# Gated cross-attention with top-2 experts: the inverse root of the head norms moves from ScalarE and VectorE to one GpSimd power

## The chip, the cores and the metric

One Trainium2 chip, eight cores. Every core runs the same program on its own two of the 16 batches; the cores exchange nothing. The metric is the device time of one execution in microseconds, that of the slowest core.

## The reference, cut to what matters

```python
def _rmsnorm(x, gamma):
    inv = jax.lax.rsqrt(jnp.mean(x * x, axis=-1, keepdims=True) + 1e-06)
    return x * inv * gamma
# attention: x (16,128,128), ctx (16,77,128), 16 heads of 8
q = (layernorm(x) @ Wq) split in heads;  k, v = (ctx @ Wkv) split in heads
q, k = _rmsnorm(q, q_gamma), _rmsnorm(k, k_gamma)
out = softmax(q @ k.T / sqrt(8)) @ v        # per head
x = x + tanh(g_xattn) * (out @ Wproj)
# experts: 8 of them, 128 -> 512 -> 128, top 2 by softmax of the router
h = silu(xn @ W1[e] + b1[e]) * (xn @ W3[e] + b3[e])
x = x + tanh(g_ffn) * sum_e combine[e] * (h @ W2[e] + b2[e])
```

The change touches `inv` alone: the inverse square root of one number per token (or key) and head.

## The kernel before, in words

The program is written by hand for each engine: every engine has one list of instructions, run in the order in which it stands in the code, and semaphores hold an instruction until what it needs is there. Nothing plans the order; a wait on one engine holds up all that stands behind it there.

A core does its two batches (b = 0, 1) together. It has three stages.

1. **Projections and head norms.** SyncE loads `a_sb` (x and ctx turned, Wq, Wkv), `b_sb` (x by token, constants, small weights) and then the first three experts' weights `w_raw` (768 KB each). TensorE makes q, k and v in PSUM banks; ScalarE squares q and k (L336, L338); VectorE sums the squares by head into `ss`, 128x64: 32 columns for q (2 batches x 16 heads), 32 for k. At L482 it scales `ss` to the mean and adds eps, and signals `ss_done`. The helper `root` on ScalarE makes `lns = ln(ss)` (L327) and `rinv = exp(-0.5 lns)` (L329). VectorE refines `rinv` by one Newton step in three linked instructions (L491, L492, L494; `link` makes VectorE wait for the instruction's own end), having multiplied k by gamma meanwhile (L485, L487). Then it multiplies q (L498) and k (L502) by `rinv`, batch after batch.
2. **Attention.** Each 32-bit number goes through TensorE as a high part (rounded to fp32r) and a low part (the rest). For q and k these stand side by side in `q_st` and `k_st`: ScalarE writes the high part (L353, L355), GpSimd a copy of the number (L249, helper `same`), VectorE the low part (L509, L512). TensorE turns them (L770), PSUM goes back to SBUF as `qS` (ScalarE, L359) and `kS` (VectorE, L517), TensorE multiplies (L817) for the row maxima (VectorE, L522), then for the scores, and so on through softmax, values, projection and the second layernorm.
3. **Experts.** Sixteen pairs of 128-wide blocks, each with matmuls of three terms (L765 to L767: high x high, low x high, high x low).

The expert weights are split into high and low in the background, in 24 pieces of 128x512: ScalarE writes the high part (`split_hi`, L322), and GpSimd the low part of the first 15 (`split_lo`, L255), as soon as the high part is there. On ScalarE three pieces stand right behind the head norms' root and ahead of the high parts of q and k; six more stand behind the two `qS` copies. On GpSimd four pieces stand right behind the four copies of q and k (`BEFORE_PROBS = (4, 1)`).

GpSimd's list ahead of those copies makes the three parts of v in bf16 (`va`): L271, L249, L275, each waiting for the one before it.

TensorE runs `WARM["norm"]` = 34 filler matmuls (L775) after the projections, while it has nothing to do.

Of the kernel before, what the change touches and what calls it, by code (L numbers as in the profile page):

```python
# [18 lines left out]
P = 128  # L19
# [17 lines left out]
NR = NB * HEADS  # L37
# [45 lines left out]
def piece(k):  # L83
    return slice(k * EW // NCH, (k + 1) * EW // NCH)


def build(nc, in_a, in_b, in_g, in_w, out):
# [4 lines left out]
    with ExitStack() as stack:  # L92
        def sb(name, shape, dt=f32):
            return stack.enter_context(nc.sbuf_tensor(name, shape, dt))

        def sem(name):
            return stack.enter_context(nc.semaphore(name))
# [21 lines left out]
        stats, mv = sb("stats", [P, NB, 6]), sb("mv", [P, NB, 2])  # L119
        eps = sb("eps", [P, 2 * NR])  # L120
        qsq, ksq = sb("qsq", [P, T]), sb("ksq", [KP, NB * D])
        ss, lns, rinv, nt1, nt2 = (sb(n, [P, 2 * NR]) for n in ("ss", "lns", "rinv", "nt1", "nt2"))
        gamma = sb("gamma", [KP, HD])
        kn, qn = sb("kn", [KP, NB * D]), sb("qn", [P, T])
        q_st, k_st = sb("q_st", [P, NB, HEADS, SLOT], f32r), sb("k_st", [KP, NB, HEADS, SLOT], f32r)
# [49 lines left out]
        init, pool_init, small_hi, wg_lo_done, tanh_done = (  # L175
            sem(n) for n in ("init", "pool_init", "small_hi", "wg_lo_done", "tanh_done"))
        cm_full, k_full, v_full, q_full, wc_done = (sem(n) for n in ("cm_full", "k_full", "v_full", "q_full", "wc_done"))
        ksq_done, qsq_done, va_done, kg_done = sem("ksq_done"), sem("qsq_done"), sem("va_done"), sem("kg_done")
        kn_done, qn_done = sem("kn_done"), sem("qn_done")
        ss_done, ln_done, root_done = sem("ss_done"), sem("ln_done"), sem("root_done")  # L180
        stats_done, var_done, half_done, ln2_done, root2_done, n21_done, r2_done = (
            sem(n) for n in ("stats_done", "var_done", "half_done", "ln2_done", "root2_done", "n21_done", "r2_done"))
        khi_done, kdup_done, klo_done = sem("khi_done"), sem("kdup_done"), sem("klo_done")
# [22 lines left out]
        def heads(ap):  # L206
            return ap.rearrange("p (h d) -> p h d", d=HD)

        def nth(b, j):

            return b * ROWG + j
# [9 lines left out]
        def by_unit(t):  # L221
            return t < LEAD or t >= PAIRS - LEAD

        def lo_on_pool(j):

            return j == 2

        @block.sync
        def _(sp):
            sp.dma_start(a_sb[:, 0:A_SPLIT], in_a[:, 0:A_SPLIT]).then_inc(a_in, 16)  # L230
            sp.dma_start(a_sb[:, A_SPLIT:A_W], in_a[:, A_SPLIT:A_W]).then_inc(xT_in, 16)
            sp.dma_start(b_sb[:, :], in_b).then_inc(b_in, 16)
            for e in range(EXPERTS):
                if e >= RAWS:
                    sp.wait_ge(hi_done[e - RAWS], NCH)
                    sp.wait_ge(lo_done[e - RAWS], NCH)
                sp.dma_start(w_raw[:, e % RAWS, :], in_w[e, :, :]).then_inc(w_in[e], 16)
            sp.wait_ge(out_ready, NB)
            sp.dma_start(out, acc[:, :]).then_inc(out_done, 16)
            sp.wait_ge(out_done, 16)  # L240

        @block.gpsimd
        def _(pool):
            def same(dst, src):

                ones = one[0:src.shape[0], :]
                while len(ones.shape) < len(src.shape):
                    ones = ones.unsqueeze(1)
                return nc.gpsimd.tensor_tensor(dst, src, ones.to_broadcast(list(src.shape)), ALU.mult)  # L249

            def split_lo(e, k):

                pool.wait_ge(hi_done[e], k + 1)
                s = piece(k)
                nc.gpsimd.tensor_tensor(w_lo[:, e, s], w_raw[:, e % RAWS, s], w_hi[:, e, s].bitcast(f32),  # L255
                                        ALU.subtract).then_inc(lo_done[e], 1)

            nc.gpsimd.memset(one[:, :], 1.0).then_inc(pool_init, 1)
            nc.gpsimd.memset(k_st[:, :, :, :].bitcast(f32), 0.0).then_inc(pool_init, 1)
            nc.gpsimd.memset(q_st[:, :, :, :].bitcast(f32), 0.0).then_inc(pool_init, 1)  # L260
            nc.gpsimd.memset(va[:, :, :, :], 1.0).then_inc(pool_init, 1)
            pool.wait_ge(pool_init, 4)
            nc.gpsimd.memset(k_st[:, :, :, MAX_ROW].bitcast(f32), 1.0).then_inc(pool_init, 1)
            pool.wait_ge(pool_init, 5)

            def part(n):
                return va[:, :, :, n * HD:(n + 1) * HD].rearrange("p b h d -> p (b h) d")

            pool.wait_ge(v1_done, 1)
            pool.wait_ge(v32_done, 1)  # L270
            nc.gpsimd.tensor_tensor(heads(v_left[:, :]), heads(v32[:, :]), part(0), ALU.subtract).then_inc(v_left_done, 1)  # L271
            pool.wait_ge(v_left_done, 1)
            same(part(1), heads(v_left[:, :])).then_inc(v2_done, 1)
            pool.wait_ge(v2_done, 1)
            nc.gpsimd.tensor_tensor(part(2), heads(v_left[:, :]), part(1), ALU.subtract).then_inc(va_done, 1)  # L275

            for b in range(NB):
                w = slice(b * D, (b + 1) * D)
                pool.wait_ge(qn_done, b + 1)
                same(q_st[:, b, :, 2 * HD:3 * HD], heads(qn[:, w])).then_inc(qdup_done, 1)  # L280
                pool.wait_ge(kn_done, b + 1)
                same(k_st[:, b, :, HD:2 * HD], heads(kn[:, w])).then_inc(kdup_done, 1)
            early = list(PIECES[:EARLY])
            for b in range(NB):
                for _ in range(BEFORE_PROBS[b]):
                    split_lo(*early.pop(0))
                for j in range(ROWG):
                    if lo_on_pool(j):

                        pool.wait_ge(p_hi_done[j], b + 1)  # L290
                        pool.wait_ge(probs_done, nth(b, j) + 1)
                        if b:
                            pool.wait_ge(pv_part, nth(b - 1, j) + 1)
                        nc.gpsimd.tensor_tensor(p_lo[:, j, :], probs[:, j, :], p_hi[:, j, :],  # L294
                                                ALU.subtract).then_inc(p_lo_done[j], 1)
            for e, k in early:
                split_lo(e, k)
            for t in range(PAIRS):

                if t >= HB:  # L300
                    pool.wait_ge(down_done, t - HB + 1)
                units = 1 if by_unit(t) else 2
                for k in range(0, 2 if t < PAIRS - TAIL else 1, units):
                    pool.wait_ge(hh_done, 2 * t + k + units)
                    s = slice(k * T, (k + units) * T)
                    nc.gpsimd.tensor_tensor(hl[:, t % HB, s], hf[:, t % FFB, s], hh[:, t % HB, s].bitcast(f32),  # L306
                                            ALU.subtract).then_inc(hl_done, units)

        @block.scalar
        def _(act):  # L310
# [5 lines left out]
            def split_hi(n):  # L316

                for _ in range(n):
                    e, k = todo.pop(0)
                    act.wait_ge(w_in[e], 16)  # L320
                    s = piece(k)
                    nc.scalar.copy(w_hi[:, e, s], w_raw[:, e % RAWS, s]).then_inc(hi_done[e], 1)  # L322

            def root(y, ln, v, bias, ready, n, ln_ready, done):

                act.wait_ge(ready, n)
                nc.scalar.activation(ln, v, ACT.Ln, bias=bias).then_inc(ln_ready, 1)  # L327
                act.wait_ge(ln_ready, n)
                nc.scalar.activation(y, ln, ACT.Exp, scale=-0.5).then_inc(done, 1)  # L329
# [7 lines left out]
            act.wait_ge(q_full, 1)  # L337
            nc.scalar.activation(qsq[:, :], q_ps, ACT.Square).then_inc(qsq_done, 1)  # L338

            act.wait_ge(pool_init, 5)  # L340
            act.wait_ge(v_full, 1)
            nc.scalar.copy(va[:, :, :, 0:HD].rearrange("p b h d -> p (b h) d"), heads(v_ps)).then_inc(v1_done, 1)
            nc.scalar.copy(v32[:, :], v_ps).then_inc(v32_done, 1)
            act.wait_ge(b_in, 16)
            nc.scalar.copy(wg_hi[:, :], wg_raw).then_inc(small_hi, 1)
            nc.scalar.copy(sel_e[:, :], sel_e_raw).then_inc(small_hi, 1)
            root(rinv[:, :], lns[:, :], ss[:, :], 0.0, ss_done, 1, ln_done, root_done)
            split_hi(3)

            for b in range(NB):  # L350
# [92 lines left out]
        def _(dve):  # L443
            ve = nc.vector
            steps = [0]

            def link(ins):

                steps[0] += 1
                ins.then_inc(dve_step, 1)  # L450
                dve.wait_ge(dve_step, steps[0])
# [21 lines left out]
            for b in range(NB):  # L473
# [9 lines left out]
                                    op0=ALU.mult, op1=ALU.add).then_inc(ss_done, 1)  # L483

            link(ve.scalar_tensor_tensor(out=gamma[:, :], in0=gk, scalar=float(HD) ** -0.5, in1=gq,  # L485
                                         op0=ALU.mult, op1=ALU.mult))
# [1 line left out]
                             ALU.mult).then_inc(kg_done, 1)  # L488

            dve.wait_ge(root_done, 1)  # L490
            link(ve.tensor_tensor(nt1[:, :], rinv[:, :], rinv[:, :], ALU.mult))  # L491
            link(ve.scalar_tensor_tensor(out=nt2[:, :], in0=nt1[:, :], scalar=-0.5, in1=ss[:, :],  # L492
                                         op0=ALU.mult, op1=ALU.mult))
            link(ve.scalar_tensor_tensor(out=rinv[:, :], in0=nt2[:, :], scalar=1.5, in1=rinv[:, :],  # L494
                                         op0=ALU.add, op1=ALU.mult))
            for b in range(NB):
                w = slice(b * D, (b + 1) * D)
                ve.tensor_tensor(heads(qn[:, w]), heads(q_ps[:, w]),  # L498
# [155 lines left out]
            def after_exp():  # L654
# [14 lines left out]
                                                op0=ALU.add, op1=ALU.add),  # L669
                lambda: ve.reciprocal(r4[:, :], s4[:, :]),  # L670
                lambda: ve.scalar_tensor_tensor(out=top[:, :, 0:2], in0=top[:, :, 0:2], scalar=gates[:, 1:2],
                                                in1=wide(r4[:, :], 2), op0=ALU.mult, op1=ALU.mult),
# [380 lines left out]
```

## Time and profile before

| | us |
|---|---|
| device time, median of 2 runs | 98.1 (97.67 to 98.53) |
| span of the slowest core (core 5), profiled execution | 96.7 |
| spans of the eight cores, same execution | 94.2 to 96.7 |
| busy on core 5: TensorE, VectorE, ScalarE, GpSimd | 73.1, 72.1, 54.7, 48.2 |

The span is from a core's first to its last instruction. The profiled execution's own device time is not listed; its span lies 1.4 us under the median of the two timed runs (98.1 - 96.7), which is taken as what lies around a span. A row of a timeline reads: start, duration, engine, line, operation, out<-in, shapes, count; in brackets how long the engine had stood idle and what ended that.

### The profile page before, as it was taken

How to read it: one execution, taken by the hardware profiler on the slowest of the kernel's cores; microseconds unless marked ns; L12 is line 12 of the kernel's file. 1: busy time of each engine (PE TensorE's matmuls, PEld its weight loads, DVE VectorE, ACT ScalarE, POOL GpSimd, SP SyncE). 2: the span in 40 equal slices, each digit the busy share in tenths (PEclk: the TensorE clock that was granted, in tenths of full speed). 3: DMA queues.
4: the chain of work that ended last, by engine and by line, in shares of the span. 5: the costliest groups of instructions: out<-in, count | busy, mean ns of one | idle time of the engine just before them, and what ended most of it. 6: DMA issues, size and time to landing. Idle time of an engine off the chain costs nothing.

```text
span 96.7 us, 2036 instructions; the slowest of 8 cores (94.2 to 96.7 us)
## 1 busy us (share of the span) xinstructions
PE 73.1 (76%) x551; PEld 67.4 (70%) x551; DVE 72.1 (75%) x156; ACT 54.7 (57%) x123; POOL 48.2 (50%) x51
## 2 busy tenths in 40 slices
PE   2899727065989510069939999999999999999960
PEld 2799625064867410067829999997899999999950
DVE  2016799958349999986791677999499989978991
ACT  3174474930269740006635397994988888666800
POOL 6504369910004799506774506785055546555910
PEclk9999985555555555555695559999999999999997
DMA  0969980044000003672018053000000000000001
GB/s 7 244 127 299 320 295 13 0 147 188 3 0 0 0 0 51 275 241 91 0 19 305 5 165 164 0 7 0 0 0 3 0 7 0 0 0 0 3 7 54
DMA packets 1883, 7.35 MB, mean 76 GB/s; under 512 B 336, under 2 KB 592, under 8 KB 1872
## 3 DMA queue, kind: packets, MB, share of 16 engines
q1 hardware_dynamic: 1728, 7.22, 24.1%
q8 instruction: 5, 0.08, 0.4%
q14 instruction: 6, 0.05, 0.2%
q10 hardware_dynamic: 144, 0.00, 0.1%
HBM read 7.09 MB, written 0.13 MB: 75 GB/s over the span
## 4 chain that ended last, share of the span: by engine, by line
PE 46%; DVE 28%; issue 9%; DMA 6%; ACT 6%; SPq 1%; DVEq 1%; ACTq 1%
PE bank L765 11%; PE bank L766 11%; PE bank L767 10%; DVE p_hi L535 9%; DMA b_sb<-in_b 6%; DVE k_st L512 6%; PE bank L770 4%; PE bank L817 3%; PE bank L959 2%; DVE xn L605 1%; DVE p_lo L542 1%; DVE acc L741 1%; DVE hf L696 1%; DVE yt L735 1%; PE bank L775 1%
## 5 line engine op out<-in xcount | busy, mean ns | idle before, releaser
L306 POOL TENSOR_TENSOR hl<-hf,hh 128x512 fp32r<-128x512 f32 (+1 forms) x18 | 19.9, 1116 | 17.8 <-ACT hh L418 17.8
L255 POOL TENSOR_TENSOR w_lo<-w_raw,w_hi 128x512 fp32r<-128x512 f32 x15 | 18.8, 1270 | 6.9 <-ACT w_hi L322 6.9
L765 PE MATMUL bank<-x2h,w_hi 128*128 128x256 f32 x64 | 19.4, 303 | 0.0
L766 PE MATMUL bank<-x2h,w_lo 128*128 128x256 f32 x64 | 19.1, 298 | 0.0
L767 PE MATMUL bank<-x2l,w_hi 128*128 128x256 f32 x64 | 19.0, 297 | 0.0
L696 DVE SCALAR_TENSOR_TENSOR hf<-bank,b_sb,hf 128x256 f32<-128x256 f32 x32 | 13.9, 475 | 3.1 <-PE bank L767 2.4
L407 ACT ACTIVATE hf<-bank,b_sb 128x256 f32<-128x256 f32 x32 | 13.4, 473 | 4.6 <-PE bank L767 4.5
L322 ACT CAST w_hi<-w_raw 128x512 fp32r<-128x512 f32 x24 | 14.1, 623 | 0.0
L775 PE MATMUL bank<-filler 128*128 128x256 f32 x67 | 12.5, 345 | 1.8 <-DVE epsc L459 1.8
L765 PEld LDWEIGHTS bank<-x2h,w_hi 128*128 128x128 f32 x64 | 13.3, 207 | 0.2
L767 PEld LDWEIGHTS bank<-x2l,w_hi 128*128 128x128 f32 x64 | 13.2, 206 | 0.0
L766 PEld LDWEIGHTS bank<-x2h,w_lo 128*128 128x128 f32 x64 | 13.2, 206 | 0.0
L775 PEld LDWEIGHTS bank<-filler 128*128 128x128 f32 x67 | 11.1, 244 | 1.7 <-issue 1.7
L418 ACT CAST hh<-hf 128x512 fp32r<-128x512 f32 (+1 forms) x20 | 10.3, 537 | 0.0
L726 DVE TENSOR_TENSOR w_lo<-w_raw,w_hi 128x512 fp32r<-128x512 f32 x9 | 9.3, 1032 | 0.0
L765 PE MATMUL bank<-hh,w_hi 128*128 128x256 f32 x32 | 9.3, 290 | 0.0
L847 PE MATMUL bank<-va,p_hi 77*128 77x26 bf16 x32 | 2.7, 183 | 8.7 <-DVE p_lo L542 8.7
L535 DVE CAST p_hi<-probs 77x512 f16<-77x512 f32 x3 | 9.1, 3019 | 0.1
L766 PE MATMUL bank<-hh,w_lo 128*128 128x256 f32 x32 | 9.0, 283 | 0.0
L767 PE MATMUL bank<-hl,w_hi 128*128 128x256 f32 x32 | 9.0, 281 | 0.0
L847 PEld LDWEIGHTS bank<-va,p_hi 77*128 77x128 f16 x32 | 2.1, 104 | 9.4 <-issue 9.0
L294 POOL TENSOR_TENSOR p_lo<-probs,p_hi 77x512 f16<-77x512 f32 x2 | 2.7, 1350 | 11.4 <-ACT p_hi L374 11.4
(141 smaller groups left out, 141.7 us busy)
## 6 DMA issues: line engine op xcount, KB each, us to landing
w_raw<-in_w SPq DMA_DIRECT2D x8, 768.0 KB, 5.0
b_sb<-in_b SPq DMA_DIRECT2D x1, 376.0 KB, 5.9
a_sb<-in_a SPq DMA_DIRECT2D x1, 270.0 KB, 3.4
a_sb<-in_a SPq DMA_DIRECT2D x1, 128.0 KB, 3.3
out_T<-acc SPq DMA_DIRECT2D x1, 128.0 KB, 1.7
gates<-in_g ACTq DMA_DIRECT2D x1, 1.0 KB, 3.6
```

The lines of the kernel that those rows point to most:

```text
L255: nc.gpsimd.tensor_tensor(w_lo[:, e, s], w_raw[:, e % RAWS, s], w_hi[:, e, s].bitcast(f32), ALU.subtract).then_inc(lo_done[e], 1)
L306: nc.gpsimd.tensor_tensor(hl[:, t % HB, s], hf[:, t % FFB, s], hh[:, t % HB, s].bitcast(f32), ALU.subtract).then_inc(hl_done, units)
L322: nc.scalar.copy(w_hi[:, e, s], w_raw[:, e % RAWS, s]).then_inc(hi_done[e], 1)
L407: nc.scalar.activation(hf[:, t % FFB, k * T:(k + 1) * T], up[t][:, k * T:(k + 1) * T], ACT.Silu, bias=b1[:, 2 * t + k:2 * t + k + 1]).then ...
L418: nc.scalar.copy(hh[:, t % HB, s], hf[:, t % FFB, s]).then_inc(hh_done, units)
L535: ve.tensor_copy(p_hi[:, j, :], probs[:, j, :]).then_inc(p_hi_done[j], 1)
L696: ve.scalar_tensor_tensor(out=hf[:, t % FFB, s], in0=gate[t][:, s], scalar=b3[:, 2 * t + k:2 * t + k + 1], in1=hf[:, t % FFB, s], op0=ALU. ...
L726: ve.tensor_tensor(w_lo[:, e, s], w_raw[:, e % RAWS, s], w_hi[:, e, s].bitcast(f32), ALU.subtract).then_inc(lo_done[e], 1)
L765: nc.tensor.matmul(dst, a_hi, b_hi, start=start, stop=False)
L766: nc.tensor.matmul(dst, a_lo, b_hi, start=False, stop=False)
L767: return nc.tensor.matmul(dst, a_hi, b_lo, start=False, stop=stop)
L775: nc.tensor.matmul(into[:, 0:2 * P], filler[:, 0:P], filler[:, :], start=True, stop=True)
```

## The change

The power is made on GpSimd: `rinv = ss ** neg_half`, where `neg_half` is a 128x64 tile of -0.5. It stands behind the three parts of v and ahead of the four copies of q and k. ScalarE's logarithm and exponential and VectorE's three refining instructions go, with the tiles `lns`, `nt1` and `nt2`. A memset of `neg_half` comes into GpSimd's start, so that the counts of `pool_init` that others wait for go up by one.

```diff
@@ gpsimd
             nc.gpsimd.memset(va[:, :, :, :], 1.0).then_inc(pool_init, 1)
-            pool.wait_ge(pool_init, 4)
+            nc.gpsimd.memset(neg_half[:, :], -0.5).then_inc(pool_init, 1)
+            pool.wait_ge(pool_init, 5)
             nc.gpsimd.memset(k_st[:, :, :, MAX_ROW].bitcast(f32), 1.0).then_inc(pool_init, 1)
-            pool.wait_ge(pool_init, 5)
+            pool.wait_ge(pool_init, 6)
...
             nc.gpsimd.tensor_tensor(part(2), heads(v_left[:, :]), part(1), ALU.subtract).then_inc(va_done, 1)
 
+            pool.wait_ge(ss_done, 1)
+            nc.gpsimd.tensor_tensor(rinv[:, :], ss[:, :], neg_half[:, :], ALU.pow).then_inc(root_done, 1)
             for b in range(NB):
@@ scalar
-            act.wait_ge(pool_init, 5)
+            act.wait_ge(pool_init, 6)
...
-            root(rinv[:, :], lns[:, :], ss[:, :], 0.0, ss_done, 1, ln_done, root_done)
             split_hi(3)
@@ vector
             dve.wait_ge(root_done, 1)
-            link(ve.tensor_tensor(nt1[:, :], rinv[:, :], rinv[:, :], ALU.mult))
-            link(ve.scalar_tensor_tensor(out=nt2[:, :], in0=nt1[:, :], scalar=-0.5, in1=ss[:, :],
-                                         op0=ALU.mult, op1=ALU.mult))
-            link(ve.scalar_tensor_tensor(out=rinv[:, :], in0=nt2[:, :], scalar=1.5, in1=rinv[:, :],
-                                         op0=ALU.add, op1=ALU.mult))
             for b in range(NB):
```

GpSimd (POOL) around the root, before; `va` is v's parts, `q_st` and `k_st` the stacked q and k:

```order
L275 TENSOR_TENSOR va<-v_left,va 78x32x8 [waits v2_done]
L249 TENSOR_TENSOR q_st<-qn,one 128x16x8 [waits qn_done]
L249 TENSOR_TENSOR k_st<-kn,one 78x16x8 [waits kn_done]
L249 TENSOR_TENSOR q_st<-qn,one 128x16x8 [waits qn_done]
L249 TENSOR_TENSOR k_st<-kn,one 78x16x8 [waits kn_done]
L255 TENSOR_TENSOR w_lo<-w_raw,w_hi 128x512 [waits hi_done0] x3
```

And the same place of GpSimd now:

```order
L276 TENSOR_TENSOR va<-v_left,va 78x32x8 [waits v2_done]
L279 TENSOR_TENSOR rinv<-ss,neg_half 128x64 [waits ss_done]
L249 TENSOR_TENSOR q_st<-qn,one 128x16x8 [waits qn_done]
L249 TENSOR_TENSOR k_st<-kn,one 78x16x8 [waits kn_done]
L249 TENSOR_TENSOR q_st<-qn,one 128x16x8 [waits qn_done]
L249 TENSOR_TENSOR k_st<-kn,one 78x16x8 [waits kn_done]
L255 TENSOR_TENSOR w_lo<-w_raw,w_hi 128x512 [waits hi_done0] x3
```

The power stands between the last part of v and the first copy of q; nothing else moved on GpSimd there.

ScalarE (ACT) between the small casts and the high parts of q and k, before:

```order
L346 CAST sel_e<-b_sb 16x8
L327 ACTIVATE lns<-ss 128x64 [waits ss_done]
L329 ACTIVATE rinv<-lns 128x64 [waits ln_done]
L322 CAST w_hi<-w_raw 128x512 [waits w_in0] x3
L353 CAST q_st<-qn 128x16x8 [waits qn_done]
```

And the same place of ScalarE now:

```order
L349 CAST sel_e<-b_sb 16x8
L325 CAST w_hi<-w_raw 128x512 [waits w_in0] x3
L355 CAST q_st<-qn 128x16x8 [waits qn_done]
```

The three weight pieces no longer stand behind a wait for `ss_done`; only the landing of the first weights (`w_in0`) holds them.

## Rows read from the trace of the kernel before

**Rows 1.** The page, its head and TensorE's granted clock in 40 slices (core 5).

```profile
span 96.7 us, 2036 instructions; the slowest of 8 cores (94.2 to 96.7 us)
...
PEclk9999985555555555555695559999999999999997
```

**Rows 2.** The cores: span and mean granted TensorE clock.

```profile
core 4: 94.7 us, clock 0.820
core 5: 96.7 us, clock 0.782
```

**Rows 3.** The chain that ended last, core 5: start, duration, what.

```profile
14.29 5.68 DVE k_st L512
```

**Rows 4.** Timeline of core 5, 9.9 to 12.8 us.

```profile
9.93 0.69 POOL L275 TENSOR_TENSOR va<-v_left,va 78x256 bf16<-78x256 f32 x1
...
10.26 0.45 DVE L482 SCALAR_TENSOR_TENSOR ss<-ss,eps 128x64 f32<-128x64 f32 x1
...
10.80 0.26 ACT L327 ACTIVATE lns<-ss 128x64 f32<-128x64 f32 x1 [2.42 <-DVE ss L482]
10.89 0.42 DVE L487 TENSOR_TENSOR kn<-bank,gamma 78x256 f32<-78x256 f32 x1
11.15 0.26 ACT L329 ACTIVATE rinv<-lns 128x64 f32<-128x64 f32 x1
11.31 1.64 ACT L322 CAST w_hi<-w_raw 128x512 fp32r<-128x512 f32 x3
11.51 0.22 DVE L491 TENSOR_TENSOR nt<-rinv 128x64 f32<-128x64 f32 x1 [0.20 <-ACT rinv L329]
...
12.50 0.29 DVE L498 TENSOR_TENSOR qn<-bank,rinv 128x128 f32<-128x128 f32 x1
```

**Rows 5.** Timeline of core 5, 12.8 to 22 us.

```profile
12.88 0.30 ACT L353 CAST q_st<-qn 128x128 fp32r<-128x128 f32 x1
...
12.93 0.40 POOL L249 TENSOR_TENSOR q_st<-qn,one 128x128 fp32r<-128x128 f32 x1 [2.31 <-DVE qn L498]
...
14.21 5.74 DVE L512 TENSOR_TENSOR k_st<-kn,k_st 78x128 fp32r<-78x128 f32 x1
...
14.87 4.94 POOL L255 TENSOR_TENSOR w_lo<-w_raw,w_hi 128x512 fp32r<-128x512 f32 x4
...
21.97 1.26 DVE L522 TENSOR_REDUCE q_st<-bank 128x4 fp32r<-128x312 f32 x3
```

**Rows 6.** Groups of GpSimd by form, core 5: busy, mean ns, idle before.

```profile
L255 POOL TENSOR_TENSOR w_lo<-w_raw,w_hi 128x512 fp32r<-128x512 f32 x15 | 18.8, 1270 | 6.9 <-ACT w_hi L322 6.9
```

**Rows 7.** DMA issues of core 5 in 2.4 to 2.6 us: KB, us to landing.

```profile
w_raw<-in_w SPq DMA_DIRECT2D x1, 768.0 KB, 8.7
```

**Rows 8.** SyncE of core 5 near 2.4 us: the first weights' issue.

```profile
2.44 0.43 SPq L237 DMA_DIRECT2D w_raw<-in_w  x1
```

**Rows 9.** Timelines of core 7, 10 to 21 us: ScalarE, GpSimd, VectorE.

```profile
10.48 1.66 ACT L322 CAST w_hi<-w_raw 128x512 fp32r<-128x512 f32 x3 [1.45 <-DMA w_raw<-in_w]
12.05 0.29 ACT L353 CAST q_st<-qn 128x128 fp32r<-128x128 f32 x1
...
11.38 0.40 POOL L249 TENSOR_TENSOR q_st<-qn,one 128x128 fp32r<-128x128 f32 x1 [0.62 <-DVE qn L498]
...
12.87 3.69 POOL L255 TENSOR_TENSOR w_lo<-w_raw,w_hi 128x512 fp32r<-128x512 f32 x3
...
12.45 4.26 DVE L509 TENSOR_TENSOR q_st<-qn,q_st 128x128 fp32r<-128x128 f32 x1 [0.52 <-ACT q_st L353]
...
20.95 0.48 DVE L522 TENSOR_REDUCE q_st<-bank 128x4 fp32r<-128x312 f32 x1
```

**Rows 10.** Timeline of core 4, 9.5 to 12 us.

```profile
9.84 0.61 POOL L249 TENSOR_TENSOR va<-v_left,one 78x256 bf16<-78x256 f32 x1
9.87 0.26 ACT L327 ACTIVATE lns<-ss 128x64 f32<-128x64 f32 x1 [0.82 <-DVE ss L482]
9.96 0.42 DVE L487 TENSOR_TENSOR kn<-bank,gamma 78x256 f32<-78x256 f32 x1
...
10.59 0.77 POOL L275 TENSOR_TENSOR va<-v_left,va 78x256 bf16<-78x256 f32 x1
...
11.87 0.29 DVE L498 TENSOR_TENSOR qn<-bank,rinv 128x128 f32<-128x128 f32 x1
```

More of the change, by code:

```diff
@@ L121, in build @@
         qsq, ksq = sb("qsq", [P, T]), sb("ksq", [KP, NB * D])
-        ss, lns, rinv, nt1, nt2 = (sb(n, [P, 2 * NR]) for n in ("ss", "lns", "rinv", "nt1", "nt2"))
+        ss, rinv, neg_half = sb("ss", [P, 2 * NR]), sb("rinv", [P, 2 * NR]), sb("neg_half", [P, 2 * NR])
         gamma = sb("gamma", [KP, HD])
@@ L179, in build @@
         kn_done, qn_done = sem("kn_done"), sem("qn_done")
-        ss_done, ln_done, root_done = sem("ss_done"), sem("ln_done"), sem("root_done")
+        ss_done, root_done = sem("ss_done"), sem("root_done")
         stats_done, var_done, half_done, ln2_done, root2_done, n21_done, r2_done = (
```

## The prediction, made before the changed kernel ran

> **What bounds the kernel now.** I read four views, in this order. The page's head [rows 1] says that core 5 is the slowest, with a span of 96.7 us, and that TensorE's granted clock is low (5 tenths, 1.2 of 2.4 GHz) over most of the first half. The view of the cores [rows 2] puts the others up to 2 us below it: core 4, at a higher mean clock (0.820 against 0.782), ends at 94.7. The chain of waits [rows 3] shows what the first stage hangs on. One VectorE instruction of 5.68 us, the low part of k (L512), stands in it. The timeline [rows 5] says why: the same line does 78x128 elements, and it starts at 14.21, shortly before GpSimd begins four weight pieces (14.87 to 19.81) that follow one another without a gap; it ends at 19.95, 0.14 us behind them. So from the first copy on GpSimd to the first row maximum (L522) the kernel goes by GpSimd's own list: 21.97 - 12.93 = 9.04 us. That copy starts when VectorE has made the normalised q (L498), and this waits for the root. The root stands on the path: what it gains or loses moves the whole list, and the rest of the kernel with it.
>
> The page "SBUF — State Buffer" of the Trainium skill (section "SBUF: two separate sides") has the rule behind that stall: VectorE with two SBUF inputs and GpSimd take one shared pair of ports as an exclusive lock, for a whole instruction. By that rule a power on GpSimd would also shut out VectorE for as long as it lasts, and the trace agrees with the rule at L512 (5.74 us beside GpSimd's pieces). What VectorE has to do meanwhile is the next point.
>
> **The change part by part.** The path from the end of `ss` to the start of L498 on core 5 [rows 4]: `ss` ends at 10.26 + 0.45 = 10.71. Before, L498 starts at 12.50. So the old root costs 1.79 us: 0.09 to ScalarE, two activations until 11.41, 0.10 back to VectorE at 11.51, then three linked instructions until 12.50.
>
> Now the path is: a step from VectorE to GpSimd, the power, a step from GpSimd to VectorE. The first step is 0.14 us (L498 ends at 12.79, GpSimd's copy starts at 12.93 [rows 4, 5]). For the second I take the step from ScalarE to VectorE, 0.10 [rows 4]. With P for the power, L498 starts at 10.95 + P, and the change on core 5 is P - 1.55 us. A power below 1.55 us gains there, one above it loses.
>
> P stands in no row. From below: an ordinary two-input instruction of GpSimd takes 0.40 us for 128 columns [rows 5] and 1.27 for 512 [rows 6], so 2.26 ns per column and 0.11 fixed; 64 columns are 0.26 us. From above: a power is a logarithm, a product and an exponential, each by polynomial if the engine has no table for them. At one pass of arithmetic for each step, and the price of a pass at most that of the ordinary instruction per column (0.145 us for 64), 36 steps are 5.3 us. That is my far end; it has no row of its own. I take 12 steps, some six for the logarithm (split, four products with sums, join) and some six for the exponential: 0.11 + 12 x 0.145 = 1.85 us, an estimate. It lies nearer to the ordinary instruction than to the far end, as the only rows on this engine are of that kind. Core 5 then moves by +0.30 us.
>
> The Trainium skill speaks against the change here: "GPSIMD Engine Reference", section "Performance pitfalls for Q7 kernels", has a chain of dependent fp32 operations at 4 cycles per element. Twelve steps over 64 columns at the 1.2 GHz of the same page would be an estimated 2.6 us, which makes core 5 later by 1.0 us instead of 0.3; no row here shows such a chain.
>
> The power also queues behind the three parts of v, which the old root did not. On core 5 that costs nothing: L275 ends at 10.62 [rows 4], ahead of `ss`. On core 4 it does [rows 10]: `ss` was there for ScalarE at 9.87, but L275 ends at 11.36, so the power can only begin there and L498 starts at 11.36 + 1.85 + 0.10 = 13.31 instead of 11.87, later by 1.44. Core 4 has a span of 94.7 and would reach 96.1, still under core 5's 97.0. But which core gets the long stretch of low clock is not fixed by the program, as all cores run the same list; in another execution a core like 4 may be the last, and would bring its own 1.44. I put +0.5 us for the slowest core, between 0.3 and 1.44 and near the former.
>
> ScalarE loses two activations. Its three weight pieces could start earlier, but the first weights land at 2.44 + 8.7 = 11.14 [rows 7, 8], and the pieces started at 11.31 [rows 4]: they gain at most 0.17. They then end at about 12.8, before the normalised q is there (12.80 + 0.29 = 13.09). So ScalarE is ready, and the high part of q follows q at once, as now. Worth nothing.
>
> VectorE loses three instructions; they are part of the 1.79. The product of k with gamma (L487, 10.89 to 11.31 [rows 4]) now lies beside the power. It has one operand in PSUM, and on core 4 the same line took the same 0.42 us beside a GpSimd instruction [rows 10]. So nothing; if the power did hold it up, L487 would run behind it, and L498 would be later by up to 0.3 us.
>
> The memset on GpSimd is one more small instruction ahead of 4.4 us of idleness there: nothing. GpSimd's four weight pieces and VectorE's stall behind them move with the copy, unchanged in length, since the order of events from L498 on is the same.
>
> Sum: 98.1 + 0.5 = 98.6 us. I work on the span of the profiled execution (96.7) and carry the difference to the median of the runs shown.
>
> **The rivals.**
>
> First, the power is nearly as cheap as an ordinary instruction, 0.26 to 1.0 us. Then q is ready while ScalarE still has weight pieces. Core 7 shows today what follows [rows 9]: its root was early, the pieces came at 10.48 with the landing, the high part of q only at 12.05, and VectorE's low part of q (L509, at 12.45) found GpSimd's list running and took 4.26 us, until three pieces were done. From the first copy (11.38) to the first maximum (20.95) core 7 needs 9.57 us, against 9.04. On core 5 with P = 0.26, L498 would start at 11.21, the copy at 11.64, the maximum at 21.21 instead of 21.97: 0.76 gained of 1.29. Time 97.4 us; at P = 1.0 about 98.1. For it: the width is small and the ordinary rows are cheap. Against it: a power is not one pass.
>
> Second, on the other side: the power takes 3.5 us or more, on GpSimd, with VectorE and TensorE both waiting behind it. It decides from P = 1.55 + 1.96 = 3.51, where the loss reaches 2%. At the far end of 5.3 us it is +3.75, 101.9 us; at 4.5, 101.1. For it: two functions for which ScalarE has tables are done in arithmetic, with an accuracy that makes a refining step needless. Against it: no GpSimd row above takes more than 2.3 ns per column for its work.
>
> Third, the order of VectorE's last low part of k and GpSimd's pieces turns over, and L512 gets in ahead of the pieces. On core 7 the time from the last L512 to the first maximum is a good 3.6 us, so the maximum would come near 18 and some 4 us would go: 94.1. For it: L512 is ready 0.66 us before the first piece [rows 5]. Against it: seven cores do the same thing today at different moments, and the change keeps the order from L498 on.
>
> Fourth, the root isn't what counts and nothing moves (98.1). Against it: the chain goes through it [rows 3 to 5]; it is part of the first rival's upper end.
>
> **How the numbers follow.** The forecast (P from 1.0 to 3.5) has 0.52, the cheap power 0.20, the long one 0.25, the turned order 0.03. Time 98.6. The range takes in the cheap power nearly whole (97.3, from 97.4 with the runs' scatter) and the long one up to P = 4.8, since behind it less than 1 in 10 is left: 101.4. The forecast's own range is 97.8 to 100.3. A change is told from none at about 2% (2 us): faster by that needs the third rival, 0.03; slower is the second with a little of the forecast's edge (core 4's extra), 0.26; the rest, 0.71, is within.
>
> **What would show it.** In the profile after: the GpSimd row of `rinv` gives P at once; L498's successor (L495) starting 0.10 behind its end, and the power starting 0.14 behind `ss` or right behind the last part of v, show the two steps. VectorE's low part of k should still take some 5.7 us on most cores. ScalarE's first weight pieces should start at the landing, near 11.2. The prediction is wrong if P lies outside 1.0 to 3.5, if a stall of VectorE has gone or grown, or if the time moves while L495's start doesn't.

## The result, and the profile after

The changed kernel takes 106.45 us (median of 2 runs, 106.44 to 106.47), against 98.1 before: a ratio of 1.083, 95% interval 1.071 to 1.095. It is slower by 8.35 us, outside the range of 97.3 to 101.4 that was forecast. In some executions the cores of one die run at a lower granted clock than the others and the time is a little longer; where that holds for nearly all runs of a kernel below, no ratio is given for it.

The page of the profile after (core 3, the slowest): the head, TensorE's granted clock by slices, and the shares of the chain that ended last.

```profile
span 104.9 us, 2029 instructions; the slowest of 8 cores (102.4 to 104.9 us)
...
PEclk9999996555555555555555557999999999999999
...
PE bank L762 11%; POOL rinv L279 10%; PE bank L763 10%; PE bank L764 10%; DVE p_hi L532 8%; DVE k_st L509 5%; PE bank L767 4%; DMA a_sb<-in_a 3%; PE bank L814 3%; PE bank L772 3%; PE bank L782 2%; PE bank L956 2%; DVE p_lo L539 1%; DVE xn L602 1%; DVE q_st L519 1%
```

The power, a single instruction, has 10% of the chain. The groups of GpSimd by form (busy, mean ns, idle before) give its price beside that of the ordinary instruction:

```profile
L255 POOL TENSOR_TENSOR w_lo<-w_raw,w_hi 128x512 fp32r<-128x512 f32 x15 | 18.7, 1265 | 7.1 <-ACT w_hi L325 7.1
...
L279 POOL TENSOR_TENSOR rinv<-ss,neg_half 128x64 f32<-128x64 f32 x1 | 10.6, 10553 | 0.0
```

10.55 us for 64 columns; an ordinary instruction does eight times as many in 1.27. On all eight cores the power takes 10.55 to 10.56 us. The timeline of core 3 from `ss` to the first weight pieces answers to [rows 4, 5]:

```profile
9.24 0.48 DVE L484 SCALAR_TENSOR_TENSOR ss<-ss,eps 128x64 f32<-128x64 f32 x1
...
10.51 1.66 ACT L325 CAST w_hi<-w_raw 128x512 fp32r<-128x512 f32 x3 [1.51 <-DMA w_raw<-in_w]
10.54 0.69 POOL L276 TENSOR_TENSOR va<-v_left,va 78x256 bf16<-78x256 f32 x1
11.19 10.55 POOL L279 TENSOR_TENSOR rinv<-ss,neg_half 128x64 f32<-128x64 f32 x1
21.85 0.29 DVE L495 TENSOR_TENSOR qn<-bank,rinv 128x128 f32<-128x128 f32 x1 [11.52 <-POOL rinv L279]
...
22.28 0.40 POOL L249 TENSOR_TENSOR q_st<-qn,one 128x128 fp32r<-128x128 f32 x1 [0.54 <-DVE qn L495]
...
23.56 5.74 DVE L509 TENSOR_TENSOR k_st<-kn,k_st 78x128 fp32r<-78x128 f32 x1
...
24.21 4.94 POOL L255 TENSOR_TENSOR w_lo<-w_raw,w_hi 128x512 fp32r<-128x512 f32 x4
...
31.31 0.87 DVE L519 TENSOR_REDUCE q_st<-bank 128x4 fp32r<-128x312 f32 x2 [0.52 <-PE bank L814]
```

(`va<-v_left,va` is the last part of v, `w_hi` and `w_lo` are the high and low parts of the weight pieces.) Three things are to be seen. `ss` is ready at 9.72, but the power waits behind the last part of v until 11.19: 1.5 us of queue on this core. From the normalised q (21.85) to the first row maximum (31.31) there are 9.46 us, as before [rows 5]. And VectorE's last low part of k has its 5.74 us again.

Where the 8.2 us between the two slowest cores went, by the starts of the same instructions in both traces (core 5 before, core 3 after, us):

```
                                 before   after   later by   change of the stretch
normalised q                     12.50    21.85    9.35       +9.35
first row maximum                21.97    31.31    9.34       -0.01
attention divided (first)        42.55    51.60    9.05       -0.29
second layernorm's first row     47.40    56.45    9.05        0.00
first expert product (hf)        56.76    65.88    9.12       +0.07
first weighting of an expert     70.43    78.67    8.24       -0.88
end of VectorE's list            94.58   102.81    8.23       -0.01
```

All of the loss is at the root. About 1.1 us come back later, most of it between the first expert product and the first weighting. The average over the eight cores says the same: 9.53 us lost up to the normalised q, 0.26 gained up to the end of attention, 1.3 gained from there to the first weighting, 8.0 us in all at the end of VectorE's list.

### The profile page after: what moved, and what is told of

Read it like the earlier page. It is cut to its first block, busy times and chain, and to the rows that moved or that the text cites. A ratio compares the mean times of both kernels' runs of the same rounds, so it can differ in the third digit from the quotient of the medians.

```text
span 104.9 us, 2029 instructions; the slowest of 8 cores (102.4 to 104.9 us)
## 1 busy us (share of the span) xinstructions
PE 74.3 (71%) x551; PEld 68.6 (65%) x551; DVE 69.7 (66%) x153; ACT 54.3 (52%) x121; POOL 58.9 (56%) x53
## 4 chain that ended last, share of the span: by engine, by line
PE 48%; DVE 22%; POOL 12%; issue 6%; ACT 4%; DMA 3%; DVEq 1%; ACTq 0%; POOLq 0%
PE bank L762 11%; POOL rinv L279 10%; PE bank L763 10%; PE bank L764 10%; DVE p_hi L532 8%; DVE k_st L509 5%; PE bank L767 4%; DMA a_sb<-in_a 3%; PE bank L814 3%; PE bank L772 3%; PE bank L782 2%; PE bank L956 2%; DVE p_lo L539 1%; DVE xn L602 1%; DVE q_st L519 1%
## 5 line engine op out<-in xcount | busy, mean ns | idle before, releaser
L762 PE MATMUL bank<-x2h,w_hi 128*128 128x256 f32 x64 | 18.9, 296 | 0.0
L763 PE MATMUL bank<-x2h,w_lo 128*128 128x256 f32 x64 | 18.6, 290 | 0.0
L772 PE MATMUL bank<-filler 128*128 128x256 f32 x67 | 14.3, 380 | 1.7 <-DVE epsc L461 1.7
L409 ACT ACTIVATE hf<-bank,b_sb 128x256 f32<-128x256 f32 x32 | 13.4, 475 | 4.2 <-PE bank L764 3.3
L772 PEld LDWEIGHTS bank<-filler 128*128 128x128 f32 x67 | 12.9, 281 | 1.7 <-issue 1.7
L762 PEld LDWEIGHTS bank<-x2h,w_hi 128*128 128x128 f32 x64 | 12.7, 199 | 0.2
L763 PEld LDWEIGHTS bank<-x2h,w_lo 128*128 128x128 f32 x64 | 12.6, 198 | 0.0
L764 PEld LDWEIGHTS bank<-x2l,w_hi 128*128 128x128 f32 x64 | 12.6, 197 | 0.0
L767 PE MATMUL bank<-b_sb,q_st 128*128 128x128 f32 x16 | 4.3, 426 | 11.3 <-DVE q_st L506 10.2
L767 PEld LDWEIGHTS bank<-b_sb,q_st 128*128 128x128 f32 x16 | 2.9, 220 | 11.8 <-issue 11.8
L279 POOL TENSOR_TENSOR rinv<-ss,neg_half 128x64 f32<-128x64 f32 x1 | 10.6, 10553 | 0.0
```

Source lines behind the costliest of these rows:

```text
L279: nc.gpsimd.tensor_tensor(rinv[:, :], ss[:, :], neg_half[:, :], ALU.pow).then_inc(root_done, 1)
L409: nc.scalar.activation(hf[:, t % FFB, k * T:(k + 1) * T], up[t][:, k * T:(k + 1) * T], ACT.Silu, bias=b1[:, 2 * t + k:2 * t + k + 1]).then ...
L762: nc.tensor.matmul(dst, a_hi, b_hi, start=start, stop=False)
L763: nc.tensor.matmul(dst, a_lo, b_hi, start=False, stop=False)
L764: return nc.tensor.matmul(dst, a_hi, b_lo, start=False, stop=stop)
L767: return nc.tensor.transpose(dst, src, ident[0:n, 0:n])
```

## The experiments

Each comparison is with runs of the kernel before on the same chip; its median was 99.0 us for e1 to e4, 99.6 for e5 to e8 and 99.3 for e9 to e11. Most of the expected times were reckoned from the 98.1 and 106.4 above, so differences to the kernel before are to be compared, not times. Where no interval is given, medians within about 1 us of each other are not told apart: the six runs of e6_low_first alone lie between 92.52 and 94.53.

### One power in 64, 8 and 1 columns: e1_early_power

```diff
+            nc.gpsimd.memset(pbase[:, :], 2.0).then_inc(pool_init, 1)
+            pool.wait_ge(pool_init, 7)
+            nc.gpsimd.tensor_tensor(pout[:, 0:1], pbase[:, 0:1], neg_half[:, 0:1], ALU.pow)
+            nc.gpsimd.tensor_tensor(pout[:, 8:16], pbase[:, 8:16], neg_half[:, 8:16], ALU.pow)
```

> The changed kernel with two small powers put into GpSimd's idle time ahead of the parts of v (base 2.0, exponent -0.5): one of 1 column, then one of 8. Theory A (the 10.55 us of the 128x64 power are work per column, 0.165 us each): the first small power takes 0.2 to 0.5 us, the second about 1.4, the main one 10.5 again, and the time stays near 106.4. Theory B (most of it is paid once, at the first power, for its code): the first small one takes some 10 us, the second and the main one under 1 us; the first then ends near 14 us, and the time falls to between 98 and 102. A price that is fixed for every power would show as three times some 10 us.

Measured: 107.09 us, ratio 1.082 (1.078 to 1.087). GpSimd's timeline on core 0:

```profile
4.24 0.56 POOL L268 TENSOR_TENSOR pout<-pbase,neg_half 128x1 f32<-128x1 f32 x1
4.76 1.65 POOL L269 TENSOR_TENSOR pout<-pbase,neg_half 128x8 f32<-128x8 f32 x1
...
10.56 10.55 POOL L283 TENSOR_TENSOR rinv<-ss,neg_half 128x64 f32<-128x64 f32 x1 [0.28 <-DVE ss L488]
```

Theory A. The first power of all, of one column, takes 0.56 us; the main one still takes 10.55. No part of the 10.55 is paid once for all powers.

### Half of the columns: e3_half_power

```diff
-            nc.gpsimd.tensor_tensor(rinv[:, :], ss[:, :], neg_half[:, :], ALU.pow).then_inc(root_done, 1)
+            nc.gpsimd.tensor_tensor(rinv[:, NR:2 * NR], ss[:, NR:2 * NR], neg_half[:, NR:2 * NR], ALU.mult)
+            nc.gpsimd.tensor_tensor(rinv[:, 0:NR], ss[:, 0:NR], neg_half[:, 0:NR], ALU.pow).then_inc(root_done, 1)
```

> The power on q's 32 columns only; k's 32 columns get the ordinary product (k's root is left out). Theory A (per column): the power takes 5.3 us, the product before it 0.2, q is ready some 5.2 us earlier than in the changed kernel, and the time is 101 to 102. Theory B (fixed): the power takes about 10 us and the time stays near 106.

Measured: 102.89 us, ratio 1.040 (1.031 to 1.050). GpSimd's timeline on core 7:

```profile
11.64 0.25 POOL L279 TENSOR_TENSOR rinv<-ss,neg_half 128x32 f32<-128x32 f32 x1
11.86 5.43 POOL L280 TENSOR_TENSOR rinv<-ss,neg_half 128x32 f32<-128x32 f32 x1
```

The product on 32 columns takes 0.25 us and the power on as many 5.43. With 1, 8, 32 and 64 columns at 0.56, 1.65, 5.43 and 10.55 us, each column costs 0.156 to 0.160 us, over a fixed part of some 0.4. The price is the work, and the time follows: half the power, about half the loss (+3.9 us against 99.0, where the whole power has +8.05 in e1_early_power).

### A root at the price of a product: e2_multiply

```diff
-            nc.gpsimd.tensor_tensor(rinv[:, :], ss[:, :], neg_half[:, :], ALU.pow).then_inc(root_done, 1)
+            nc.gpsimd.tensor_tensor(rinv[:, :], ss[:, :], neg_half[:, :], ALU.mult).then_inc(root_done, 1)
```

> The changed kernel with an ordinary product in place of the power: rinv = ss * -0.5, so the root is left out and the head norms are wrong in value; all else is as in the changed kernel. It is what the change would bring if the power cost no more than the ordinary instruction. If the loss is the power's length alone: that GpSimd row takes about 0.26 us, q is ready about 1.3 us earlier than in the kernel before on cores where the parts of v are not later than ss, and the time is 97.4 to 98.1 (ScalarE's weight pieces then come ahead of the high part of q, as on core 7 of the kernel before, and VectorE's first low part takes over 4 us instead of its last). Rival: something else of the change costs (the queue on GpSimd, ScalarE's earlier pieces): then the time stays above 99.

Measured: 97.30 us, 1.7 under the kernel before on that chip. So nothing of the change costs but the power itself: with the same queue on GpSimd and the same early pieces on ScalarE, it would be a gain. On three cores (2, 5 and 7) q was ready well before ScalarE had finished its pieces, and the form that core 7 showed before [rows 9] came back, with 10.0 us from q to the first maximum; on cores 4 and 6 it was VectorE's first low part of k that stalled (4.50 us), with 9.2. Core 2's timeline:

```profile
10.97 0.32 POOL L279 TENSOR_TENSOR rinv<-ss,neg_half 128x64 f32<-128x64 f32 x1 [0.23 <-DVE ss L484]
...
11.40 0.29 DVE L495 TENSOR_TENSOR qn<-bank,rinv 128x128 f32<-128x128 f32 x1
...
13.32 3.71 POOL L255 TENSOR_TENSOR w_lo<-w_raw,w_hi 128x512 fp32r<-128x512 f32 x3
...
13.70 3.48 DVE L506 TENSOR_TENSOR q_st<-qn,q_st 128x128 fp32r<-128x128 f32 x1 [1.31 <-ACT q_st L355]
```

On average over the cores q comes 0.56 us earlier than in the kernel before and the first maximum 0.49. The stretch from the first expert product to the first weighting is shorter here by 0.8 us too (12.8 against 13.6 on average), as in the changed kernel. So that gain has nothing to do with the power's length. It does not need the change either: the stretch takes 12.93 us on core 1 of the kernel before, and 12.4 to 13.4 on the cores of e6_low_first and e9_low_first_again, which keep the old root. Its cause was not found.

### The kernel before without the refining step: e4_no_refining

```diff
             dve.wait_ge(root_done, 1)
-            link(ve.tensor_tensor(nt1[:, :], rinv[:, :], rinv[:, :], ALU.mult))
...
-                                         op0=ALU.add, op1=ALU.mult))
```

> The kernel before without its three refining instructions on VectorE (the Newton step is left out, so rinv keeps ScalarE's accuracy); logarithm and exponential stay. The three are linked and take 0.33 us each, so q is ready 0.99 us earlier. If the path from the root goes through GpSimd's list alone, the time is 97.1. Rival: ScalarE's weight pieces hold the high part of q by then (first weights land near 10.5 to 11.1, pieces end 1.6 later), VectorE's first low part takes the stall, and 0.5 of the 0.99 is lost: 97.6.

Measured: 98.76 us, ratio 0.995 (0.991 to 1.000). A gain of 0.3 by the medians and 0.5 by the ratio, at the edge of what the runs can tell; that is the rival's size (0.5) and not the theory's 1.0. The trace decides it: on all eight cores the high part of q waited for ScalarE's pieces, and 9.9 to 10.0 us passed from q to the first maximum instead of 9.47. Of the 1 us that q gains, this order takes back half.

### The power beside the old root: e5_power_beside

```diff
+            pool.wait_ge(ss_done, 1)
+            nc.gpsimd.tensor_tensor(pout[:, :], ss[:, :], half[:, :], ALU.pow)
             for b in range(NB):
```

(in the kernel before, whose root stays; `pout` is read by nobody)

> The kernel before with its own root, and a 128x64 power into a tile that nobody reads, at the place where the changed kernel has its power. GpSimd's list is late by 10.6 us, ScalarE's root is not. Theory C (the power keeps VectorE's two-input instructions out for as long as it lasts, as the weight pieces do): the first refining instruction (L491, start near 11.5) takes some 10 us, q is ready only near 22 to 23 and the time is 107 to 108. Theory D (a power reads and writes so seldom that VectorE gets in between): L491 takes its 0.22 us, q's parts on VectorE and ScalarE are done by 15, GpSimd's copies follow the power at some 21.5, the last low part of k has no weight pieces to wait for, the first row maximum comes near 26 instead of 31, and the time is 101 to 103.

Measured: 103.44 us, +3.9. Core 7's timeline:

```profile
11.66 10.56 POOL L280 TENSOR_TENSOR pout<-ss,half 128x64 f32<-128x64 f32 x1
11.88 0.22 DVE L498 SCALAR_TENSOR_TENSOR rinv<-nt,rinv 128x64 f32<-128x64 f32 x1
...
13.63 0.28 DVE L516 TENSOR_TENSOR k_st<-kn,k_st 78x128 fp32r<-78x128 f32 x1
22.18 0.40 POOL L250 TENSOR_TENSOR q_st<-qn,one 128x128 fp32r<-128x128 f32 x1
...
23.61 3.73 POOL L256 TENSOR_TENSOR w_lo<-w_raw,w_hi 128x512 fp32r<-128x512 f32 x3
```

Theory D. VectorE's instructions with two inputs in SBUF ran in 0.22 and 0.28 us in the midst of the power, and all four low parts took 0.28 to 0.29 on every core. The power does not shut VectorE out; the subtractions of the weight pieces do. Why the two differ (theory D says that a power seldom reads and writes) is not shown. As all four low parts were done when the pieces began, none stalled, and the first maximum came at 26.92 though GpSimd's copies started 9.5 us later than they could have (22.18, with q ready at 12.50). That also tells the two ways of being late apart: a late GpSimd alone costs 3.9 us here, a late root 8.35.

### The stall taken away: e6_low_first, again as e9_low_first_again

```diff
             early = list(PIECES[:EARLY])
+            pool.wait_ge(klo_done, NB)
```

> The kernel before with one wait on GpSimd: the four weight pieces behind the copies of q and k start only when VectorE has written both low parts of k (klo_done). If the stall of 5.7 us at the last low part is the pieces' doing and the path goes through it, that instruction takes under 0.6 us, the first row maximum comes 3.5 to 4 us earlier (near 18), the pieces start at most 0.4 us later, and the time falls by 2.5 to 4 us. Rival: the stall only moves on to the next VectorE instruction beside the pieces (the two copies of kS out of PSUM, at most one SBUF operand each) or is given back at the probabilities: then the time falls by less than 1 us.

> e6_low_first once more, with more rounds, for an interval. Theory as there, with what it measured: 5 to 7 us under the kernel before. The rival (the stall is given back later) would need it above 97.

Measured: 93.19 us against 99.56, and 93.29 against 99.25: 6.4 and 6.0 under the kernel before, by one wait. No ratio could be given, but the runs do not come near each other: the slowest of the fourteen with the wait took 94.53 us, the fastest of the eighteen of the kernel before beside them 98.59. Core 3's timeline in the first of them:

```profile
12.51 0.29 DVE L499 TENSOR_TENSOR qn<-bank,rinv 128x128 f32<-128x128 f32 x1
...
14.22 0.48 DVE L513 TENSOR_TENSOR k_st<-kn,k_st 78x128 fp32r<-78x128 f32 x1
...
14.81 0.63 PE L771 MATMUL bank<-b_sb,q_st 128*128 128x128 f32 x4
14.84 0.48 DVE L518 CAST kS<-bank 128x312 fp32r<-128x312 f32 x1
14.93 4.94 POOL L255 TENSOR_TENSOR w_lo<-w_raw,w_hi 128x512 fp32r<-128x512 f32 x4
...
16.62 1.25 DVE L523 TENSOR_REDUCE q_st<-bank 128x4 fp32r<-128x312 f32 x3
```

The low part takes 0.48 us instead of 5.74. Counted from q, the pieces start only 0.05 us later than on core 5 of the kernel before [rows 4, 5] (2.42 against 2.37), and the first maximum comes after 4.11 us instead of 9.47; on the eight cores it is 4.07 to 4.21. VectorE's copies out of PSUM and its maxima run beside the pieces at their usual length. The gain is above what was expected (2.5 to 4), in part since the expected 3.6 us from the last low part to the maximum came from core 7, where TensorE's turns ran at the low clock (1.09 us for four); here they took 0.63 at the granted clock of 1.0. The first maximum comes 5.4 us earlier than in the kernel before on average over the cores, and another 0.9 (1.6 in e9_low_first_again) comes between there and the end.

### The pieces behind the probabilities too: e7_all_first

```diff
-BEFORE_PROBS = (4, 1)
+BEFORE_PROBS = (4, 0)
...
+            pool.wait_ge(p_hi_done[3], NB)
+            pool.wait_ge(p_lo_done[1], NB)
             for e, k in early:
```

> As e6_low_first, and the other eleven pieces of GpSimd's first fifteen also start only when the last high parts of the probabilities and VectorE's second low part of column group 1 are there. The casts of the probabilities on VectorE (2.39 and 6.25 us in the kernel before) then take under 1 us each. Theory: another 6 to 8 us go from the attention stage, of which 2 to 4 come back at the second layernorm and the first expert matmuls, beside which the pieces now lie; the time is 88 to 93. Rival: TensorE waits for the low parts of experts 1 to 4, or VectorE's layernorm steps stall as long as the casts did: 94 or more.

Measured: 92.28 us, 0.9 under e6_low_first by the medians, which the runs do not tell from nothing (91.89 to 93.30 here). The casts went from 2.39 and 6.25 us to 1.17 and 0.42 on every core. From the first maximum to the end of attention there are 14.2 to 15.3 us on seven cores (19.6 on the eighth), where e6_low_first has 19.5 to 20.7. But the second layernorm's first row then came 6.5 us behind it instead of 4.84, and the first expert product 10.35 to 10.5 behind that instead of 7.4 to 9.4, on the same seven cores: most of the 5 us is given back, as the pieces now lie there. The theory's size was too high, the rival's place was right.

### The order on ScalarE: e8_pieces_later, and all together: e10_together

```diff
-            split_hi(3)
...
                 nc.scalar.copy(k_st[:, b, :, 0:HD], heads(kn[:, w])).then_inc(khi_done, 1)
+            split_hi(3)
```

(with e6's wait and without the refining step; e10_together has e7's edits as well)

> The kernel before without its refining step, with the wait of e6_low_first, and with ScalarE's first three weight pieces behind the high parts of q and k instead of ahead of them. In e4_no_refining the 1 us won at the root was half lost as the high part of q waited for those pieces. If that is the cause, the whole 0.99 us now stands beside the gain of e6_low_first: the time is 0.8 to 1.2 us under that kernel's. Rival: the pieces now hold up ScalarE's qS copies (0.59 us each) by up to 1.6 us: no gain over e6_low_first, or a loss.

> All edits that helped by their median in one kernel: no refining, GpSimd's pieces behind the low parts of k, ScalarE's pieces behind the high parts of q and k, and the other eleven GpSimd pieces behind the last high parts of the probabilities (the refining step is left out). If the gains of e7_all_first (0.9 over e6_low_first) and e8_pieces_later (1.2) add up: 91.0 to 91.5. Rival: in e7_all_first the pieces already lie beside the second layernorm (5.4 to 6.5 us from the attention's end to the second row, against 4.8), and with the attention still shorter TensorE waits for low parts of weights there: no better than e8_pieces_later (92.0).

Measured: 92.01 us for the first, 1.2 under e6_low_first by the medians. The runs overlap (90.55 to 93.58 against 92.52 to 94.53), and the traces bear out about half of it at the root: on average over the cores q comes 0.86 us earlier than in e6_low_first, but the first maximum only 0.52. The 4.1 us between them have become 4.3 on five cores (on core 0 the `qS` copy waits for the moved pieces, as the rival has it) and 4.7 to 4.9 on three, on two of which VectorE's product of k with the root took 0.95 us beside GpSimd's last part of v and its first copy.

90.43 us for the second, ratio 0.901 (0.884 to 0.917) to the kernel before. This is the version that beats both kernels. Neither has the refining step. Under its own comparison e10_together lies by 8.8 us, e8_pieces_later by 7.5; how much of the 1.3 us between them is e7's edit is not shown.

### The power in the freed kernel: e11_power_low_first

```diff
             early = list(PIECES[:EARLY])
+            pool.wait_ge(klo_done, NB)
```

(in the changed kernel)

> The changed kernel (with its power of 10.55 us) and the wait of e6_low_first. The loss by the power and the gain by the wait are apart in place: the power holds back the start of q, the wait frees what lies behind it. If they add: 106.4 - 6.4 = 100 us, above the kernel before still. Rival: some of the power's length was hidden behind nothing that the wait frees, or the later start meets the weights differently: off that sum by over 2 us.

Measured: 103.80 us, ratio 1.039 (1.029 to 1.049). The sum of 100 was off by 3.8; the rival holds. Part of the 3.8 is no effect of the kernel: the kernel before has 99.25 here and had 98.1 in the pair from which the 106.4 came (1.15), and the wait is worth 6.0 and not 6.4 in this comparison (0.4). The remaining 2.2 are what the power costs more with the wait than without: 10.5 us over e9_low_first_again, not 8.35. The windows of core 1 (length; busy time of TensorE, its weight loads, VectorE, ScalarE and GpSimd; granted clock; DMA share and GB/s) show one reason:

```profile
11.00:14.00 3.00, 0.08 (x1) 0.00 (x0) 0.64 (x3) 1.58 (x3) 2.70 (x1) 0.84 0.83 272
14.00:22.00 8.00, 0.00 (x0) 0.00 (x0) 0.04 (x1) 0.00 (x0) 7.86 (x1) 0.50 0.02 8
22.00:24.00 2.00, 0.71 (x4) 0.74 (x5) 2.00 (x8) 0.99 (x4) 1.60 (x4) 0.50 0.00 0
24.00:30.00 6.00, 5.03 (x42) 4.61 (x40) 3.55 (x9) 4.29 (x8) 5.34 (x6) 0.50 0.01 1
```

TensorE had nothing to do while the power ran, its granted clock fell to 0.50, and the turns behind it ran at that. On all eight cores 5.42 us passed from q to the first maximum, against 4.12 to 4.15 on seven cores of e9_low_first_again and 4.90 on the eighth. The power is not the only way there: three cores of e7_all_first (3, 4 and 7), whose list is that of e6_low_first up to this place, had 5.42 too. In the changed kernel the slow turns cost nothing, since VectorE's 5.74 us stall covered them; in the kernel before, core 4 with turns of 0.63 us and core 5 with 1.09 both had 9.47.

A second place is the layernorm, whose first row comes 6.1 us after the attention instead of 4.84: there a third weight piece of GpSimd followed without a gap, and two refining instructions on 128x1 took 0.69 and 1.10 us beside the pieces. Half of that comes back at the second row, and e3_half_power shows the same 6.1. A third is the experts: in the changed kernel the stretch from the first product to the first weighting was 0.8 us shorter than in the kernel before, but e9_low_first_again has the short form already, so that nothing is left to gain there (13.0 us on average against 12.8).

## Why the prediction was wrong

**The step that failed** is the size of P, the power's length: "an estimate" of 1.85 us from twelve passes at 0.145 us each. It measured 10.55, twice even the far end of 5.3. The ordinary instruction has 2.3 ns per column, and the power 160: seventy passes' worth, not twelve. Both the number of passes and the ceiling on it were reckoned from arithmetic, not from a row, and that the estimate should lie near the ordinary rows, "as the only rows on this engine are of that kind", was no evidence. A rival with the right mechanism (the long power, 0.25) had the right sign and place, but its far end was drawn too low, and with it the range. That the loss is the power's length and nothing else is what e2_multiply (no loss with a product in its place) and e3_half_power (half the length, half the loss) show.

**The path.** L498 at 10.95 + P on core 5, a break-even at 1.55 us: the two steps measured 0.14 (core 2, where `ss` ended at 10.90 and the power began at 11.04) and 0.11 (21.74 to 21.85), against 0.14 and 0.10. With P = 10.55 the formula gives +9.00; core 5 was later by 9.25, core 3 by 9.51. Right, and the queue behind the parts of v is what is on top: over the eight cores q came 9.5 us later on average (12.09 to 21.61).

**The queue on GpSimd** was put at +0.2 us on the slowest core. It held the power back by 1.47 us on core 3. Right in kind; `ss` and v's parts come in an order that differs by core and execution.

**VectorE's and ScalarE's part.** The product with gamma took its 0.42 us beside the power on cores 2, 4 and 6, as forecast. ScalarE's pieces started at the landing of the weights (10.51 on core 3), also as forecast. The stall of VectorE moved along unchanged, 5.74 us. All eight cores have the same form now, since q is late and ScalarE is always ready.

**The lock on the ports.** The prediction took the rule of the Trainium skill ("SBUF — State Buffer", section "SBUF: two separate sides") for the power too. e5_power_beside says otherwise: two-input instructions of VectorE ran at full speed inside the power. Here the measurement decides. For the subtractions of the weight pieces the trace agrees that VectorE is shut out, and for longer than one instruction: it waits 3.48 to 5.75 us, until three or four pieces of 1.27 us are done. That the rule does not hold for the power changed nothing in the sum, as VectorE had nothing of that kind to do.

The other page, "GPSIMD Engine Reference", section "Performance pitfalls for Q7 kernels", with its chain of dependent operations, pointed to the right side; the 2.6 us estimated from it with twelve steps are still a fourth of the 10.55 measured, and no run shows such a chain.

**The rivals.** The cheap power's course (core 7's form) was right as a mechanism: e2_multiply brought it out on three cores and e4_no_refining on seven. The size at the first maximum fits too (0.49 us gained on average in e2_multiply, where 0.76 was put for P = 0.26), but not the time: e2_multiply gained 1.7 us, of which 0.8 is the shorter stretch in the experts. The turned order, given 0.03 as an accident, can be had on purpose with one wait, and is worth 6 us. The forecast priced it at 4, from a core at the low clock.

**What was not forecast** is the 1.1 us that come back on the slowest core: 0.3 between the first maximum and the end of attention and 0.9 in the first experts, less 0.07 lost between them.

## What to carry to other kernels

An instruction whose function the trace does not show has no upper bound from the rows of its neighbours. If its price decides the sign, put one small copy of it into idle time, at two widths, and read the duration before building on it. When an engine is replaced on a critical path, look for what the new engine's list already holds ahead of the instruction, and what idles meanwhile. And an instruction that takes twenty times its usual length beside another engine's stream is worth more attention than the arithmetic ahead of it: here one wait gave 6 us where the root had 1.8 in all.

## What the runs showed of the hardware that was not expected

- GpSimd's power costs 0.16 us per column (128 partitions, fp32): 0.56, 1.65, 5.43 and 10.55 us for 1, 8, 32 and 64 columns. The 0.56 is the first power of its program: it lies on the same line as the others (0.16 per column over some 0.4), so the first use was no dearer.
- During a power VectorE's two-input instructions in SBUF keep their length (0.22 to 0.29 us); beside GpSimd's subtractions of 128x512 the same ones wait until three or four such subtractions, one right behind the other, are done (up to 5.75 us).
- While the power ran TensorE idled, and its granted clock fell to the lower of its levels (0.50). Where the work behind it was not covered by another stall, it took 1.3 us more (5.42 against 4.12). The same fall and the same 5.42 us were seen without a power on three of eight cores of e7_all_first.
